# Five warm-up matmuls removed between the x half and the u half of the first k projection

## The chip, the cores and the metric

The kernel runs on all 8 cores of one Trainium2 chip, each with its own 2 of the 16 batch entries; no core talks to another. The time is the device time in microseconds of the slowest core. Weights are shared inputs that every core loads for itself.

## The reference

Three transformer parts follow each other on x (16, 128, 256) and a context u of the same shape. Cut to what matters:

```python
# L0: self attention; positions 0..127 and 128..255 have their own weights
for i, (s, e) in enumerate(((0, 128), (128, 256))):
    h = einsum('od,bdl->bol', Wqkv[i], x[:, :, s:e]) + einsum('od,bdl->bol', Winj[i], u[:, :, s:e])
q, k, v = split(concat(chunks, axis=2), 3, axis=1)           # 16 heads of 64
score = einsum('bndi,bndj->bnij', q + r_w_bias, k) / 8
x = norm(Wo @ (softmax(score) @ v) + bo + x)                  # over the model dimension
# L1: twice a cross attention over u with 16 heads of 128 and one bias key, then an MLP of 1024
x = x + cross_attention(layer_norm(x), u);  x = x + cross_attention(layer_norm(x), u)
x = x + gelu(layer_norm(x) @ w_fc1 + b_fc1) @ w_fc2 + b_fc2
```

So q, k and v of L0 are each a sum of two products, one on x and one on u.

## The kernel before, in words

Every engine has its own hand-written program, and semaphores tie them together. TensorE's program is what matters here.

L0 is worked through in 8 pairs of heads. For each pair TensorE projects k and q (`k0`, `q0`), forms the scores, transposes the probabilities, weights v and adds the output product. Weights come in pieces. Most of them go through a ring of four `raw` buffers and are split by ScalarE (`short_hi`, line 520) and VectorE or GpSimd (`short_lo`, lines 741 and 444) into two float32r parts, so that a product is three passes (lines 161 to 163). The first four pieces, k and q of pairs 0 and 1, are not split: they are loaded straight into unused parts of `v_sb` (`direct[0]` to `direct[3]`) and multiplied as plain float32 by `project_direct`. A float32 matmul stands in the trace as two records, so one half of such a projection, 2 matmuls of 256 columns, is a row of x4.

`project_direct` (from line 968) does one of these four jobs: wait for the piece (`direct_in`), two matmuls on X, two on u_raw (both line 979), all into one PSUM bank; the last one counts `proj_done`, on which ScalarE (`k0h`, `q0h`, lines 536 and 534) and then VectorE (`k0l`, `q0l`) wait. Only the first job waits for X and for u themselves: X ahead of its first matmul, u ahead of its third.

`keep_warm(count)` (line 1091) issues `count` matmuls of the constant tile `mean_w` by the constant tile `ones`, 128 columns each, into bank 3; nobody reads the result, and nobody counts them. It is called four times: 7 ahead of the first job (`WARM_UPS`), 5 within it between its X half and its u half (`WARM_LOAD`), 9 and 3 near the end.

The DMA queue of SyncE issues in this order: X, direct 0, u_raw, direct 1, small (biases and the identity), direct 2, direct 3, then four raw pieces of 512 KB, the first of which is v's. X, u_raw and the direct pieces are 256 KB each.

Behind the four direct jobs TensorE forms the scores of the first batch entry (`scores0`, line 1045, which read `k0` and `q0` of pair 0), then projects v from the first raw piece (lines 161 to 163, `short_lo` and `z_hi`).

Of the kernel before, what the change touches and what calls it, by code (L numbers as in the profile page):

```python
# [76 lines left out]
LONG = [x for x in RING if x[0] in HELD]  # L77
CROSS_PIECES = in_steps(SPLIT_CROSS[0], STEPS) + in_steps(SPLIT_CROSS[1], STEPS)
RAW_SLOTS, SHORT_SLOTS, LONG_SLOTS = 4, 5, 4
WARM_UPS, WARM_LOAD, WARM_NORM, WARM_TRANSPOSED = 7, 5, 9, 3  # L80
HI_ACT = 1024
LO_DVE = 448
LO_DVE_CROSS = 640
# [54 lines left out]
def piece_of(job):  # L138

    kind = job[0]  # L140
    if kind in ("k0", "q0"):
        return (kind[0], job[1]) if (kind[0], job[1]) in HALVES else ("qk", job[1])
    if kind == "v0":
        return job[:3]
    return ("qo", job[1], job[2] // 2) if kind == "Q" else ("kv", *job[1:])
# [26 lines left out]
def build(nc, d, out):  # L172
    with ExitStack() as ctx:
# [143 lines left out]
        def bank_of(n):  # L317

            return (PJ + TB)[n] if n < len(AHEAD) else PJ[n % 2]
# [648 lines left out]
        def _(pe):  # L968
            def project_direct(job):

                n, piece = JOB[job], piece_of(job)
                bank, w = bank_of(n), direct[DIRECT.index(piece)]
                pe.wait_ge(direct_in[DIRECT.index(piece)], 16)
                for src, moving in enumerate((X, u_raw)):
                    if n == 0:
                        pe.wait_ge((x_in, u_in)[src], 16)
                    for c in range(2):
                        cut = slice(256 * c + P * src, 256 * c + P * src + P)
                        ins = pe.matmul(bank[:, 256 * c:256 * c + 256], w[:, cut], moving[:, :, P * c:P * c + P],  # L979
                                        start=src == 0 and c == 0, stop=src == 1, skip_group_check=True)  # L980
                    if n == 0 and src == 0:

                        keep_warm(WARM_LOAD)
                ins.then_inc(proj_done, 1)

            def project(job):
# [104 lines left out]
            def keep_warm(count):  # L1091

                for _ in range(count):
                    pe.matmul(banks[3][:, 0:P], ones[:], mean_w[:], start=True, stop=True)
# [43 lines left out]
            for job in AHEAD:  # L1138
                project_direct(job)
# [201 lines left out]
```

## Time and profile before

| | us |
|---|---|
| runs of the kernel before | 252.56, 252.69, 281.02 |
| their median | 252.69 |
| the profiled execution | 252.12 |
| its span (slowest of 8 cores) | 250.2 |
| spans of the 8 cores | 248.0, 249.3, 248.6, 250.2, 250.2, 248.8, 249.5, 248.9 |

The span runs from a core's first to its last instruction. The profile's page shows core 3. Busy shares of its span: TensorE 96%, ScalarE 75%, VectorE 70%, GpSimd 41%. In the timeline a row is a run of like instructions: when the first starts and how long the run lasts, with the engine's idle time before it and what ended that in brackets. The ends of matmuls are modelled and overlap the next row a little; starts are exact.

### The profile page before, as it was taken

How to read it: one execution, taken by the hardware profiler on the slowest of the kernel's cores; microseconds unless marked ns; L12 is line 12 of the kernel's file. 1: busy time of each engine (PE TensorE's matmuls, PEld its weight loads, DVE VectorE, ACT ScalarE, POOL GpSimd, SP SyncE). 2: the span in 40 equal slices, each digit the busy share in tenths (PEclk: the TensorE clock that was granted, in tenths of full speed). 3: DMA queues.
4: the chain of work that ended last, by engine and by line, in shares of the span. 5: the costliest groups of instructions: out<-in, count | busy, mean ns of one | idle time of the engine just before them, and what ended most of it. 6: DMA issues, size and time to landing. Idle time of an engine off the chain costs nothing.

```text
span 250.2 us, 5643 instructions; the slowest of 8 cores (248.0 to 250.2 us)
## 1 busy us (share of the span) xinstructions
PE 241.1 (96%) x1952; PEld 220.6 (88%) x1952; DVE 176.4 (70%) x381; ACT 187.0 (75%) x489; POOL 103.0 (41%) x108
## 2 busy tenths in 40 slices
PE   7998999999999999999999999999999999998895
PEld 6886788778879879779899999999999999997895
DVE  1269688876879896749666767966956799964641
ACT  3288798786979897646887788966788899965480
POOL 0004647543326554322673434652277366620010
PEclk9999999999999999999999999999999999999999
DMA  6983352387220432533583632565544367400001
GB/s 141 306 250 100 115 170 86 96 167 118 88 85 3 128 113 98 128 127 91 161 231 108 179 141 103 156 184 94 125 162 168 95 199 211 47 4 0 0 3 42
DMA packets 10075, 30.17 MB, mean 121 GB/s; under 512 B 1120, under 2 KB 2880, under 8 KB 10048
## 3 DMA queue, kind: packets, MB, share of 16 engines
q1 hardware_dynamic: 9616, 28.25, 39.8%
q10 hardware_dynamic: 432, 1.57, 2.7%
q8 instruction: 16, 0.26, 0.5%
q14 instruction: 11, 0.09, 0.2%
HBM read 29.54 MB, written 0.28 MB: 119 GB/s over the span
## 4 chain that ended last, share of the span: by engine, by line
PE 67%; DVE 15%; ACT 9%; issue 4%; POOL 2%; DMA 2%; SPq 0%; DVEq 0%; ACTq 0%; POOLq 0%
PE bank L161 13%; PE bank L163 12%; PE bank L162 12%; PE bank L1199 5%; PE bank L1115 5%; PE bank L979 3%; DVE short_lo L741 3%; PE bank L1045 3%; PE bank L1070 3%; PE bank L1055 3%; PE bank L1106 3%; ACT pB L602 3%; ACT pA L602 2%; DVE pA L853 2%; DMA v_sb<-in_w_halves 2%
## 5 line engine op out<-in xcount | busy, mean ns | idle before, releaser
L444 POOL TENSOR_TENSOR short_lo<-raw,short_hi 128x576 fp32r<-128x576 f32 (+1 forms) x28 | 37.9, 1355 | 61.5 <-ACT short_hi L520 61.3
L467 POOL TENSOR_TENSOR v_sb<-v_sb,c_rsum 128x256 f32<-128x256 f32 x32 | 19.5, 611 | 31.8 <-DVE c_rsum L825 31.8
L520 ACT ACTIVATE short_hi<-raw 128x1024 fp32r<-128x1024 f32 x30 | 32.0, 1065 | 0.0
L741 DVE TENSOR_TENSOR short_lo<-raw,short_hi 128x448 fp32r<-128x448 f32 (+2 forms) x30 | 28.6, 954 | 2.1 <-ACT short_hi L520 1.9
L679 ACT ACTIVATE v_sb<-bank,c_nmax 128x129 f32<-128x129 f32 x64 | 23.0, 365 | 8.8 <-DVE c_nmax L931 8.2
L481 POOL TENSOR_TENSOR pB<-pB,rsumB 128x512 f32<-128x512 f32 x16 | 18.4, 1152 | 20.0 <-DVE pA L853 18.3
L444 POOL TENSOR_TENSOR long_lo<-raw,long_hi 128x384 fp32r<-128x384 f32 (+1 forms) x17 | 20.5, 1208 | 11.7 <-ACT long_hi L520 11.5
L161 PE MATMUL bank<-q0h,long_hi 128*128 128x256 f32 x64 | 20.6, 322 | 0.4 <-DVE v_sb L766 0.4
L928 DVE COPY v_sb<-bank 128x256 f32<-128x256 f32 x32 | 13.6, 425 | 9.9 <-PE bank L1106 9.0
L1199 PE MATMUL bank<-k_sb,v_sb 128*128 128x129 f32 x128 | 19.9, 277 | 0.2
L547 ACT ACTIVATE k_sb<-bank,small 128x256 f32<-128x256 f32 x32 | 13.5, 475 | 8.4 <-PE bank L163 8.1
L1115 PE MATMUL bank<-v_sb 128*128 128x128 f32 x128 | 19.5, 274 | 0.1
L673 ACT ACTIVATE av_hi<-bank,small 128x256 fp32r<-128x256 f32 x32 | 15.2, 476 | 5.8 <-PE bank L1115 4.7
L602 ACT ACTIVATE pA<-bank,nmaxA 128x256 f32<-128x256 f32 x32 | 15.0, 477 | 5.6 <-DVE nmaxA L841 5.6
L161 PE MATMUL bank<-c_lo,short_hi 128*128 128x256 f32 x64 | 19.1, 298 | 0.0
L161 PE MATMUL bank<-long_lo,av_hi 128*128 128x256 f32 x64 | 18.3, 286 | 0.4 <-DVE av_lo L817 0.4
L161 PE MATMUL bank<-short_lo,c_hi 128*128 128x256 f32 x64 | 18.4, 287 | 0.3 <-DVE short_lo L741 0.3
L741 DVE TENSOR_TENSOR long_lo<-raw,long_hi 128x640 fp32r<-128x640 f32 (+1 forms) x17 | 16.7, 983 | 2.6 <-ACT long_hi L520 2.6
L817 DVE SCALAR_TENSOR_TENSOR av_lo<-bank,small,av_hi 128x256 fp32r<-128x256 f32 x32 | 15.4, 480 | 4.3 <-ACT av_hi L673 3.8
L520 ACT ACTIVATE long_hi<-raw 128x1024 fp32r<-128x1024 f32 x17 | 18.0, 1060 | 0.0
L162 PE MATMUL bank<-q0h,long_lo 128*128 128x256 f32 x64 | 18.0, 281 | 0.0
L162 PE MATMUL bank<-c_hi,short_lo 128*128 128x256 f32 x64 | 18.0, 281 | 0.0
(166 smaller groups left out, 864.2 us busy)
## 6 DMA issues: line engine op xcount, KB each, us to landing
raw<-in_w SPq DMA_DIRECT2D x47, 512.0 KB, 4.0
v_sb<-in_w_halves SPq DMA_DIRECT2D x4, 256.0 KB, 6.0
v_sb<-shift_dram ACTq DMA_DIRECT2D x2, 512.0 KB, 5.2
u_raw<-in_out_biases SPq DMA_DIRECT2D x6, 128.0 KB, 7.7
shift<-shift_dram SPq DMA_DIRECT2D x1, 512.0 KB, 7.2
shift<-shift_dram ACTq DMA_DIRECT2D x1, 512.0 KB, 6.4
X<-in_x SPq DMA_DIRECT2D x1, 256.0 KB, 3.2
u_raw<-in_u SPq DMA_DIRECT2D x1, 256.0 KB, 5.1
```

What stands on the lines that cost most here:

```text
L161: pe.matmul(out, w_hi, m_lo, start=start, stop=False, skip_group_check=skip)
L162: pe.matmul(out, w_lo, m_hi, start=False, stop=False, skip_group_check=skip)
L163: return pe.matmul(out, w_hi, m_hi, start=False, stop=stop, skip_group_check=skip)
L444: pool.tensor_tensor(lo[:, cut], raw_of(piece)[:, cut], hi[:, cut].bitcast(F32), ALU.subtract).then_inc(split_lo_pool, 1)
L467: pool.tensor_tensor(cp[i][:, :, 0:P], cp[i][:, :, 0:P], factor, ALU.mult).then_inc(norm_done, 1)
L481: pool.tensor_tensor(probs[1][b][:], probs[1][b][:], factor, ALU.mult).then_inc(normB_done, 1)
L520: act.activation(hi[:, cut], raw_of(piece)[:, cut], ACT.Copy).then_inc(split_hi_act, 1)
L602: ins = act.activation(probs[x][b][:, it, :], pair_bank(s, x)[:, L * it:L * it + L], ACT.Exp, bias=nmax[x][:, b, it:it + 1], accum_out=sum ...
L679: ins = act.activation(cp[u % 3][:, b, :], SB[u % 2][:, 256 * b:256 * b + P + 1], ACT.Exp, bias=c_nmax[:, u % 3, b:b + 1], accum_out=c_sum ...
L741: dve.tensor_tensor(lo[:, cut], raw_of(piece)[:, cut], hi[:, cut].bitcast(F32), ALU.subtract).then_inc(split_lo_dve, 1)
L1115: ins = pe.matmul(weighted(u)[:, P * b:P * b + P], v_sb[:, b, P * (h - 3):P * (h - 3) + P], cpT[u % 2][:, b, :], start=True, stop=True)
L1199: ins = pe.matmul(SB[u % 2][:, 256 * b:256 * b + P + 1], q_sb[u % 2][:, b, :], k_sb[:, h - 1, b, :], start=True, stop=True)
```

## The change

The call of `keep_warm(WARM_LOAD)` within the first direct job is gone, and with it the constant. TensorE's program loses 5 matmuls, which are 10 records and as many weight loads; the programs of the other engines and the queues are the same.

```diff
-WARM_UPS, WARM_LOAD, WARM_NORM, WARM_TRANSPOSED = 7, 5, 9, 3
+WARM_UPS, WARM_NORM, WARM_TRANSPOSED = 7, 9, 3
...
                         ins = pe.matmul(bank[:, 256 * c:256 * c + 256], w[:, cut], moving[:, :, P * c:P * c + P],
                                         start=src == 0 and c == 0, stop=src == 1, skip_group_check=True)
-                    if n == 0 and src == 0:
-
-                        keep_warm(WARM_LOAD)
                 ins.then_inc(proj_done, 1)
```

## Rows read from the trace of the kernel before

**Rows 1.** The page: TensorE's line of part 1, and part 4 by engine.
```profile
PE 241.1 (96%) x1952; PEld 220.6 (88%) x1952; DVE 176.4 (70%) x381; ACT 187.0 (75%) x489; POOL 103.0 (41%) x108
PE 67%; DVE 15%; ACT 9%; issue 4%; POOL 2%; DMA 2%; SPq 0%; DVEq 0%; ACTq 0%; POOLq 0%
```

**Rows 2.** The table of cores: span, mean granted clock.
```profile
core 3: 250.2 us, clock 1.000
core 4: 250.2 us, clock 1.000
core 5: 248.8 us, clock 1.000
core 6: 249.5 us, clock 1.000
```

**Rows 3.** Timeline, TensorE, core 3: start us, us, what [idle before].
```profile
5.04 2.07 PE L979 MATMUL bank<-X,v_sb 128*128 128x256 f32 x4 [0.51 <-DMA v_sb<-in_w_halves]
6.90 2.34 PE L1094 MATMUL bank<-mean_w,ones 128*128 128x128 f32 x10
9.03 1.47 PE L979 MATMUL bank<-u_raw,v_sb 128*128 128x256 f32 x4
10.34 1.03 PE L979 MATMUL bank<-X,v_sb 128*128 128x256 f32 x4
...
15.62 0.39 PE L1045 MATMUL bank<-k0l,q0h 64*128 64x256 f32 x2
```

**Rows 4.** The same of core 4.
```profile
5.87 2.07 PE L979 MATMUL bank<-X,v_sb 128*128 128x256 f32 x4 [1.35 <-DMA v_sb<-in_w_halves]
7.74 1.83 PE L1094 MATMUL bank<-mean_w,ones 128*128 128x128 f32 x10
9.41 1.03 PE L979 MATMUL bank<-u_raw,v_sb 128*128 128x256 f32 x4
...
15.54 0.39 PE L1045 MATMUL bank<-k0l,q0h 64*128 64x256 f32 x2
```

**Rows 5.** The same of core 5.
```profile
5.41 1.13 PE L979 MATMUL bank<-X,v_sb 128*128 128x256 f32 x4 [0.89 <-DMA v_sb<-in_w_halves]
6.38 1.28 PE L1094 MATMUL bank<-mean_w,ones 128*128 128x128 f32 x10
7.87 1.13 PE L979 MATMUL bank<-u_raw,v_sb 128*128 128x256 f32 x4 [0.21 <-DMA u_raw<-in_u]
...
14.11 0.39 PE L1045 MATMUL bank<-k0l,q0h 64*128 64x256 f32 x2
```

**Rows 6.** The same of core 6.
```profile
4.32 1.88 PE L979 MATMUL bank<-X,v_sb 128*128 128x256 f32 x4
6.03 1.28 PE L1094 MATMUL bank<-mean_w,ones 128*128 128x128 f32 x10
8.37 1.13 PE L979 MATMUL bank<-u_raw,v_sb 128*128 128x256 f32 x4 [1.06 <-DMA u_raw<-in_u]
...
14.61 0.39 PE L1045 MATMUL bank<-k0l,q0h 64*128 64x256 f32 x2
...
15.83 0.50 PE L161 MATMUL bank<-short_lo,z_hi 128*128 128x512 f32 x1 [0.24 <-DVE short_lo L741]
```

**Rows 7.** Timeline, ScalarE, core 3: when u_raw is first read.
```profile
6.83 0.63 ACT L585 ACTIVATE u_hi<-u_raw 128x512 fp32r<-128x512 f32 x1 [2.26 <-DMA u_raw<-in_u]
```

**Rows 8.** Timeline, TensorE, core 1: the u half.
```profile
7.60 1.13 PE L979 MATMUL bank<-u_raw,v_sb 128*128 128x256 f32 x4 [0.27 <-DMA u_raw<-in_u]
```

**Rows 9.** Timeline, ScalarE, core 6: the first split.
```profile
13.46 1.06 ACT L520 ACTIVATE short_hi<-raw 128x1024 fp32r<-128x1024 f32 x1 [1.44 <-DMA raw<-in_w]
```

**Rows 10.** Stretches of core 0's end: busy time per engine, then granted clock.
```profile
246.00:247.80 1.80, 0.00 (x0) 0.00 (x0) 0.00 (x0) 0.00 (x0) 0.00 (x0) 1.00 0.43 146
247.90:248.00 0.10, 0.00 (x0) 0.00 (x0) 0.00 (x0) 0.00 (x0) 0.00 (x0) 0.61 0.00 0
```

## The prediction

> **What bounds the kernel now.** I began with the page: the chain of work that ended last is two thirds TensorE, and TensorE is busy nearly all of the span [rows 1]. So whatever delays TensorE at the start should arrive at the end. The table of cores tests that, since the reported time is that of the slowest core: cores 3 and 4 are the slowest with 250.2 us, core 6 has 249.5 and core 5 has 248.8 [rows 2]. Then I read TensorE's matmuls in order of time on single cores. The first score matmul (line 1045) starts at 15.62 us on core 3, 15.54 on core 4 and 14.11 on core 5 [rows 3 to 5], and span less that start is 234.6, 234.7 and 234.7 us. Behind the first scores all cores do the same thing at the same pace, and a microsecond of difference there is a microsecond at the end. Core 6 starts its scores at 14.61 and ends at 249.5, which is 234.9: it waits 0.24 us more for the first split weights [rows 6]. The changed place, some 10 us into the kernel, therefore lies on the path of the slowest core.
>
> Now look at what makes cores 3 and 4 slow. The four records of the first product with X take 2.07 us there, and 1.13 us on core 5 [rows 3 to 5]; the ten records of the five warm-up matmuls take 2.34 us on core 3, 1.83 on core 4 and 1.28 on core 5. That is TensorE's clock: the lower level, 1.2 GHz, on cores 3 and 4, the upper, 2.4 GHz, on core 5 (the granted-clock column reads 1.00 here on all of them, so the level is read from durations). When does it rise on the slow ones? On core 3 the u part takes 1.47 instead of 1.03 us; a loss of 0.44 us at half speed is 0.88 us of low clock, so it rose at 9.03 + 0.88 = 9.9 us. On core 4 the warm-ups lost 1.83 - 1.28 = 0.55 us, so it rose at 7.74 + 1.1 = 8.8 us. Both had idled just ahead of X (0.51 and 1.35 us, waiting for weights), and from the first X matmul to the rise TensorE worked without a pause for 4.9 and 3.0 us. Core 6 had no idle time ahead of X, and its clock rose within the X product. Which cores are caught is partly chance: core 5 idled 0.89 us at the same place and was already at the upper level.
>
> Beside such a sentence the Trainium skill can be put (TensorE: Matmul & The Clock Gate, Part 1): it says that the slow level is the default, that activity releases it, and that the point of the rise varies from run to run of one kernel. The trace agrees, with rises from within the X product (core 6) to 9.9 us (core 3) in one execution.
>
> **The change, part by part.** It removes five matmuls of 128 columns, ten records, and adds and moves nothing. The wait for u that stood behind them now stands directly behind the X product.
>
> *What is saved.* From the start of the warm-ups to the start of the u part are 9.03 - 6.90 = 2.13 us on core 3 and 9.41 - 7.74 = 1.67 us on core 4 [rows 3, 4]. Was u there? On core 3 ScalarE begins to read it at 6.83 us [rows 7], before the X product is through, so u follows at once and there is no gap. But the 2.13 us aren't all won: the low level stays until 9.9 us all the same, and now it is real work that runs slowly. The u part and the three direct products behind it take 14.11 - 7.87 = 6.24 us at the upper level (core 5, from u to the first scores). Core 3 would start u at 6.90, be low for 3.0 us, losing 1.5 us, and start its scores at 6.90 + 6.24 + 1.5 = 14.64 instead of 15.62: 1.0 us gained. Core 4: 7.74 + 6.24 + 0.55 = 14.53 instead of 15.54, again 1.0 us. In the execution shown, core 6 would then be the slowest, at 249.5.
>
> *What isn't saved.* On three of eight cores (1, 5, 6) TensorE waits for u in spite of the warm-ups and starts the u part at 7.60, 7.87 and 8.37 us [rows 5, 6, 8]. There the five matmuls lie in a wait, and removing them gives nothing.
>
> *What is lost.* This is the term on which I decide. Take a core that is at the lower level at X, as 3 and 4 are, and whose u comes as late as on 1, 5 and 6. An X product that begins at 5.41 as on core 5 and takes 6.90 - 5.04 = 1.86 us at the lower level is through at 7.27, and TensorE then idles 0.6 us until 7.87; with core 6's u it idles longer still. Before, the warm-ups filled that gap, up to 2.13 us of it. Core 3 idled 0.51 us ahead of X and had to work 4.9 us more for its rise, core 4 idled 1.35 and worked 3.0 more. If a gap of that size now stands behind X, the stretch of unbroken work begins again at u, with the rise 3.0 to 4.9 us behind it, and half of that is lost: 1.5 to 2.45 us. The scores then start at 7.60 + 6.24 + 1.5 = 15.3 us at the earliest and at 8.37 + 6.24 + 2.45 = 17.1 at the latest; with the mean u of the three cores, 7.95, and the mean loss, 1.98, at 16.2. Against 15.62 that is 0.6 us later for the slowest core (-0.3 to +1.5). No row shows such a gap behind X at the lower level, so a cost of nothing is the lower bound: then the rise comes as before and the core gains.
>
> How often do the two meet? Two of eight cores here kept the low level through X, three of eight had a late u. If these are independent, a core has both with 2/8 x 3/8 = 9%, and one of eight has it in 1 - 0.91^8 = 54% of executions. The time is set by whichever core is caught.
>
> The rule of the Trainium skill that bears on this stands in the same page, section "Loop structure matters more than you think": a wait for a DMA between bursts of matmuls lets the engine fall to its lower level, so bursts belong back to back. It speaks against this change. The same page (Part 1) puts the whole cost of the ramp below 1% of a typical span; an estimate by that figure would keep the change under 2.5 us in either direction.
>
> Nothing else moves: VectorE's and ScalarE's orders are as before. Only the memory transfers could hold an earlier TensorE back. On core 6 the first split waits for raw weights until 13.46 us, and its product starts 15.83 - 13.46 = 2.37 us later [rows 6, 9]. That is a floor of its own for core 6, and another reason why the gain stops there.
>
> **The rivals.**
> *The gain comes through* (faster side). No core has both misfortunes; 3 and 4 gain 1.0 us each and core 6, bound by u and by raw weights, becomes the slowest at 249.5: 0.7 us less. It decides where u arrives before a low X product ends, or where the gap is too short to matter. For it speaks that core 3 and core 4 both had u in time; against it that three others hadn't.
> *Nothing changes.* The slowest core is at the upper level and waits for u anyway, so its time is unchanged, within 0.2 us. Against it speaks that the two slowest are at the lower level.
> *The clock falls on a core that had it* (slower side). Core 6 would idle from the end of X, about 6.0 us, to 8.37: 2.3 us. In the execution shown it idled 1.06 us there and the next products still took 1.13 us, the upper level. But core 0 at its end, with no matmul after 246 us, shows a granted clock of 1.00 until 247.8 and of 0.61 in the last tenth [rows 10]. So a fall after some 2 us of idling can't be excluded. The price would be that of the lost term, 1.5 to 2.45 us on core 6, thus scores at 16.1 to 17.1 and 0.5 to 1.4 us more at the end.
>
> **How the numbers follow.** The sum is made against the profiled execution, 252.12 us with a span of 250.2, so 1.9 us lie around it. The median of the runs is 252.69. I take the change of the slowest core, +0.6, onto the median: 253.3 us. Chances: the late rise 0.55, the gain 0.25 (252.0 us), nothing 0.12 (252.7), the fall 0.06 (253.7), something that no row shows 0.02. The range reaches from a full 1.0 us of gain, 251.7, to the latest scores, 17.06 us or 1.4 us more, 254.1; the forecast's own part of it is 252.4 to 254.1. Every case stays far inside 2% (5 us), about what a measurement of this kernel can tell from no change, so: faster by over 2% 0.01, within 2% 0.97, slower by over 2% 0.02.
>
> **What would show it.** In the changed profile the u part follows the X product on line 979 directly, or a wait "until DMA u_raw" stands ahead of it. Right would be: a slowest core whose X product takes about 2.07 us, then an idle gap of over half a microsecond, then products of the direct weights that still take over 1.7 us each, scores behind 15.8 us, and span less start of the scores again 234.6 to 235. If no core starts its scores behind 15.0 us, the gain came through. Wrong altogether would be a difference that arises behind the first scores, since all cores keep their distance there now.

## The result: 0.4% slower, and the profile after

| | before | after |
|---|---|---|
| median of 22 runs each, us | 252.80 | 253.87 |
| ratio to before, 95% interval | | 1.0038 [1.0023, 1.0053] |
| profiled execution, us (its span) | 252.12 (250.2) | 254.80 (252.9) |

In some executions, one of the 22 of after among them (280.60 us), all cores of a die run longer at a lower clock whatever the kernel, and ratios and counts here leave those out.

The profiled execution of after is its longest but for that one, 0.9 us above its median, so it shows the mechanism large. The table of cores of the changed kernel answers to [rows 2]:

```profile
core 0: 250.1 us, clock 0.993
core 1: 252.5 us, clock 0.986
core 2: 249.7 us, clock 1.000
core 3: 251.5 us, clock 1.000
core 4: 252.9 us, clock 0.987
core 5: 249.3 us, clock 1.000
core 6: 251.0 us, clock 1.000
core 7: 252.4 us, clock 0.986
```

Three of the four slowest cores (1, 4, 7) have a mean granted clock below 0.99, where before every core read 1.000. TensorE's timeline on core 4, the slowest, to be read against [rows 3, 4]:

```profile
1.17 3.17 PE L1091 MATMUL bank<-mean_w,ones 128*128 128x128 f32 x14 [1.17 <-POOL ones L432]
4.36 1.13 PE L979 MATMUL bank<-X,v_sb 128*128 128x256 f32 x4
9.92 2.07 PE L979 MATMUL bank<-u_raw,v_sb 128*128 128x256 f32 x4 [4.43 <-DMA u_raw<-in_u]
11.78 1.91 PE L979 MATMUL bank<-X,v_sb 128*128 128x256 f32 x4
13.49 1.41 PE L979 MATMUL bank<-u_raw,v_sb 128*128 128x256 f32 x4
14.73 1.03 PE L979 MATMUL bank<-X,v_sb 128*128 128x256 f32 x4
...
18.28 0.39 PE L1042 MATMUL bank<-k0l,q0h 64*128 64x256 f32 x2
```

The X half takes 1.13 us, so the clock was up. Then TensorE idles 4.43 us for u, and the u half, which is as much work, takes 2.07 us: the clock has fallen. The stretches of this core say when (us, then busy time of TensorE, weight loads, VectorE, ScalarE and GpSimd, then granted clock, share of the DMA engines, GB/s):

```profile
4.20:7.40 3.20, 1.26 (x6) 0.68 (x4) 0.63 (x1) 0.00 (x0) 0.00 (x0) 1.00 0.90 186
7.50:14.20 6.70, 4.28 (x10) 3.48 (x11) 1.39 (x2) 1.23 (x2) 0.00 (x0) 0.50 1.01 305
14.30:20.00 5.70, 5.70 (x35) 4.69 (x34) 2.68 (x4) 3.84 (x5) 0.00 (x0) 1.00 0.49 164
```

The clock is at 1.2 GHz from about 7.5 to 14.2 us. At the upper level the scores would have started at 9.92 + 6.24 = 16.16; they start at 18.28, so 2.1 us went to the clock and 0.5 us, against the 15.62 of [rows 3], to a u that landed late in this execution. Span less start of the scores is 252.9 - 18.28 = 234.6 us, as before, and it is 234.6 or 234.7 on all eight cores: the difference arises ahead of the first scores and is carried through. Cores 1 and 7, whose clock also was up at X, wait 1.82 and 1.21 us for u and start their scores at 17.87 and 17.74; with u at 8.83 and 8.56 that is a loss of 2.8 and 2.9 us, the largest of this profile. On core 0 (u at 7.54, scores at 15.47) it is 1.7.

The other way to lose stands on core 3, whose clock was still low at X and whose u came late:

```profile
5.36 2.07 PE L979 MATMUL bank<-X,v_sb 128*128 128x256 f32 x4 [0.84 <-DMA v_sb<-in_w_halves]
8.49 2.08 PE L979 MATMUL bank<-u_raw,v_sb 128*128 128x256 f32 x4 [1.06 <-DMA u_raw<-in_u]
10.36 1.91 PE L979 MATMUL bank<-X,v_sb 128*128 128x256 f32 x4
12.07 1.42 PE L979 MATMUL bank<-u_raw,v_sb 128*128 128x256 f32 x4
...
16.87 0.39 PE L1042 MATMUL bank<-k0l,q0h 64*128 64x256 f32 x2
```

The scores start 16.87 - 8.49 = 8.4 us behind u instead of 6.24: 2.1 us lost. Core 2 shows what the change saves where u is there in time: no idle time behind X, and scores at 15.07, against 15.62 and 15.54 on the low cores of before. But such a core isn't always saved: core 6 is low at X too and has no idle time behind it, but X starts only at 6.31 (weights) and the clock is low until 12.3 us, so its scores start at 16.35. Core 2:

```profile
4.88 2.07 PE L979 MATMUL bank<-X,v_sb 128*128 128x256 f32 x4 [0.36 <-DMA v_sb<-in_w_halves]
6.77 2.08 PE L979 MATMUL bank<-u_raw,v_sb 128*128 128x256 f32 x4
```

Core 6, then core 7 from u on:

```profile
6.31 2.07 PE L979 MATMUL bank<-X,v_sb 128*128 128x256 f32 x4 [1.79 <-DMA v_sb<-in_w_halves]
8.18 1.91 PE L979 MATMUL bank<-u_raw,v_sb 128*128 128x256 f32 x4
...
16.35 0.39 PE L1042 MATMUL bank<-k0l,q0h 64*128 64x256 f32 x2
...
8.56 2.08 PE L979 MATMUL bank<-u_raw,v_sb 128*128 128x256 f32 x4 [1.21 <-DMA u_raw<-in_u]
...
17.74 0.39 PE L1042 MATMUL bank<-k0l,q0h 64*128 64x256 f32 x2
```

A profile is one execution; the spans and clocks of all runs tell how often. A core that fell reads below 1: the 6.7 us at half clock of core 4 are 3.35 / 252.9 = 0.013, hence its 0.987, and 0.993 is about half as long. A clock that merely rises late still reads 1.000, as on cores 2, 3, 5 and 6. Over 21 runs of after, 168 core executions: 57 had fallen, and their mean span is 250.9 us at 0.993 (51 of them) and 252.5 us at 0.986 (6), against 249.8 us for the others. The slowest core had fallen in 12 of the 21 runs. In the 63 runs of the kernel before that stand beside the experiments, 504 core executions, 11 had, and each of the 11 was the slowest core of its run.

Falls aren't the whole loss. In the other 9 of the 21 runs the slowest core had not fallen, and its span was 251.5 to 252.5 us. If the fallen cores are left out of every run, the median of the slowest span goes from 251.9 to 251.2 us; in the kernel before it is 250.6 to 250.8 on the three chips. So a rough estimate from these spans gives falls somewhat over half of the loss. That the rest is the late rise of core 3 and core 6 is likely, not shown: a clock that rises late can't be counted without a profile.

### The profile page after: what moved, and what is told of

It reads as the page before. It is cut to its first block, busy times and chain, and to the rows that moved or that the text cites. A ratio compares the mean times of both kernels' runs of the same rounds, so it can differ in the third digit from the quotient of the medians.

```text
span 252.9 us, 5623 instructions; the slowest of 8 cores (249.3 to 252.9 us)
## 1 busy us (share of the span) xinstructions
PE 239.7 (95%) x1942; PEld 218.8 (87%) x1942; DVE 176.2 (70%) x381; ACT 186.9 (74%) x489; POOL 103.0 (41%) x108
## 4 chain that ended last, share of the span: by engine, by line
PE 66%; DVE 15%; ACT 9%; issue 4%; DMA 3%; POOL 1%; SPq 0%; DVEq 0%; ACTq 0%; POOLq 0%
PE bank L161 12%; PE bank L163 12%; PE bank L162 12%; PE bank L1196 5%; PE bank L1112 5%; PE bank L979 3%; DMA u_raw<-in_u 3%; DVE short_lo L741 3%; PE bank L1042 3%; PE bank L1067 3%; PE bank L1052 3%; PE bank L1103 3%; ACT pB L602 3%; ACT pA L602 2%; DVE pA L853 2%
```

## The experiments

All ratios are to runs of the kernel before on the same chip, and different chips served for different rows, so two ratios compare only roughly. "Fallen" counts core executions with a mean granted clock below 0.996, 8 to a run: 16 are two runs, 32 are four.

| kernel | matmuls ahead, between | ratio [95%] | fallen |
|---|---|---|---|
| before | 7, 5 | 1 | 11 of 504 |
| after | 7, 0 | 1.0038 [1.0023, 1.0053] | 57 of 168 |
| wait for u, then the five | 7, 5 | 1.0071 [1.0050, 1.0091] | 11 of 32 |
| no wait for u in the first projection | 7, 0 | 1.0000 [0.9974, 1.0026] | 6 of 64 |
| ten between | 7, 10 | 1.0032 [1.0020, 1.0044] | 0 of 40 |
| no matmuls ahead either | 0, 0 | 1.0040 [1.0021, 1.0059] | 0 of 88 |
| u half held back | 7, 0 | 1.0093 [1.0066, 1.0120] | 28 of 48 |
| u half held back, front filled | 12, 0 | 1.0060 [1.0017, 1.0104] | 7 of 16 |
| the five ahead of X | 12, 0 | 0.9964 [0.9950, 0.9978] | 0 of 32 |
| the same, another chip | 12, 0 | 0.9971 [0.9949, 0.9993] | 0 of 72 |
| ten ahead, five between | 10, 5 | 0.9997 [0.9970, 1.0024] | 1 of 88 |
| twelve ahead, five between | 12, 5 | 0.9992 [0.9958, 1.0026] | 1 of 96 |
| sixteen ahead | 16, 0 | 0.9987 [0.9959, 1.0014] | 0 of 40 |
| u on ScalarE's queue | 12, 0 | 1.0060 [1.0031, 1.0089] | 24 of 80 |

**Is it the work, or that it fills the wait?** The five stay, but behind the wait for u:

```diff
                         pe.wait_ge(x_in, 16)
...
                     if n == 0 and src == 0:
+                        pe.wait_ge(u_in, 16)
                         keep_warm(WARM_LOAD)
```

> The five warm-up matmuls stand between the halves as in the kernel before, but the wait for u stands ahead of them instead of behind them. Theory (the removed matmuls mattered only because they kept TensorE at work while u was on its way): the idle gap is that of the changed kernel, with its low clock, and the five matmuls now lie on the path as well, 1.1 us at the upper and 2.1 us at the lower level: about 3 us above the kernel before, 2 above the changed one (ratio 1.010 to 1.013). Rival (so much TensorE work ahead of the u part raises the clock, wherever it stands): within 1 us of the kernel before (ratio under 1.004).

Slower than before, and by the middle value slower than after too (the two intervals just touch), with a third of the cores fallen, as in after. So the same five matmuls, where they fill no wait, don't protect. But the size was 0.7%, neither the 1.0 to 1.3 of the theory nor below the rival's 0.4. The theory charged the five in full; a reason for less, argued from one core and not tested, is that where the clock is low they take their share of the slow time that real work would else have had. On core 4 of this run the low stretch lies mostly under them, and the u half behind is partly up again:

```profile
5.84 1.13 PE L980 MATMUL bank<-X,v_sb 128*128 128x256 f32 x4 [1.40 <-DMA v_sb<-in_w_halves]
7.59 2.48 PE L1095 MATMUL bank<-mean_w,ones 128*128 128x128 f32 x10 [0.61 <-DMA u_raw<-in_u]
9.85 1.63 PE L980 MATMUL bank<-u_raw,v_sb 128*128 128x256 f32 x4
11.32 1.03 PE L980 MATMUL bank<-X,v_sb 128*128 128x256 f32 x4
```

**Take the wait away.**

```diff
-                for src, moving in enumerate((X, u_raw)):
-                    if n == 0:
+                for src, moving in enumerate((X, X if n == 0 else u_raw)):
+                    if n == src:
```

> The changed kernel, but the first projection multiplies X where it should multiply u (this part of the computation is replaced), so that nothing waits for u there; the second projection waits for it, behind two halves more of work. Theory (the loss is the idle gap between the halves): the clock does not fall on any core, the slowest cores are those that were at the lower level at X, and they are 0.7 to 1.0 us faster than before: ratio 0.996 to 0.998. Rival (transfers that land later, or raw weights, make the loss): the time stays that of the changed kernel, ratio 1.003 or more.

By the middle value the loss of after is gone (the two intervals just overlap), but the gain of 0.2 to 0.4% that was expected isn't there, and the clock still fell in 6 of 64 core executions. The wait moved: the second projection needs weights that land later than u, and TensorE idles there instead. Core 2, the slowest of this profile, is one where the clock then fell; core 6 idled longer, ahead of X and here, and kept it:

```profile
4.55 2.60 PE L979 MATMUL bank<-X,v_sb 128*128 128x256 f32 x8
9.19 2.06 PE L979 MATMUL bank<-X,v_sb 128*128 128x256 f32 x4 [2.03 <-DMA v_sb<-in_w_halves]
...
5.54 1.99 PE L979 MATMUL bank<-X,v_sb 128*128 128x256 f32 x8 [1.01 <-DMA v_sb<-in_w_halves]
9.74 1.13 PE L979 MATMUL bank<-X,v_sb 128*128 128x256 f32 x4 [2.22 <-DMA v_sb<-in_w_halves]
```

In 6 of 8 runs the slowest core was a fallen one. So it doesn't matter for which transfer TensorE waits, only that it idles; and since no transfer was moved, transfers that land later can't be the loss as far as it is gone.

**Make the gap longer, then fill the front.** Both kernels wait for the second weights ahead of the u half, the first with 7 and the second with 12 matmuls ahead of X:

```diff
                         pe.wait_ge((x_in, u_in)[src], 16)
+                        if src == 1:
+                            pe.wait_ge(direct_in[1], 16)
```

> The changed kernel with a longer gap behind X on purpose: the u half of the first projection also waits for the weights of the second one, which land 0.2 to 1.5 us behind u. Theory (the clock falls on cores whose gaps ahead of X and behind it together are long): more cores with a granted clock of 0.993 or 0.986 than in the changed kernel, at least four of eight in the profile, and 1 to 2 us above the changed kernel, ratio to before 1.006 to 1.012. Rival (the length of the gap doesn't matter once there is one; the first products of the second projection then wait no more): ratio 1.003 to 1.005.

> The kernel with the u half held back until the second weights have landed, which cost 0.9% with 7 matmuls in front, but with 12 in front. Theory (what brings the clock down is the sum of the idle times ahead of X and behind it, so filling the first protects against the second): few cores at 0.993, none at 0.986, and at least 1.5 us faster than with 7 in front: ratio to before 0.998 to 1.003. Rival (the gap behind X alone brings the clock down): a quarter of the cores or more at 0.993 or 0.986 again, ratio 1.006 or more.

The longer gap costs 0.9%, more than twice what the change costs, with over half of the core executions fallen, as its theory had it. With the front filled it costs 0.6%: a little less, with two intervals that overlap, and only two runs of it. In number the rival of the second expectation is met: the gap behind X is enough by itself. In the profile with the filled front the X half takes 1.03 to 1.27 us, so no core is low throughout X, and the three longest gaps (1.99, 2.06 and 2.23 us) brought the clock down, the others, up to 1.77 us, didn't. Cores 1 and 6:

```profile
6.45 1.04 PE L981 MATMUL bank<-X,v_sb 128*128 128x256 f32 x4
9.55 1.73 PE L981 MATMUL bank<-u_raw,v_sb 128*128 128x256 f32 x4 [2.06 <-DMA v_sb<-in_w_halves]
11.08 1.91 PE L981 MATMUL bank<-X,v_sb 128*128 128x256 f32 x4
...
6.19 1.03 PE L981 MATMUL bank<-X,v_sb 128*128 128x256 f32 x4
8.99 1.10 PE L981 MATMUL bank<-u_raw,v_sb 128*128 128x256 f32 x4 [1.77 <-DMA v_sb<-in_w_halves]
```

With 7 in front, core 4 of the run above (five behind the wait) fell with 1.40 us idle ahead of X and only 0.61 behind it, which would fit if idle time on both sides added up. It is not so simple: core 6 of the run without a wait for u kept its clock with 1.01 us ahead and 2.22 behind, and core 2 of the same execution lost it with no idle time ahead and 2.03 behind.

**What the seven ahead are worth once the five are gone.**

```diff
-WARM_UPS, WARM_NORM, WARM_TRANSPOSED = 7, 9, 3
+WARM_UPS, WARM_NORM, WARM_TRANSPOSED = 0, 9, 3
```

> The changed kernel without the 7 warm-up matmuls ahead of X too, so that no matmul comes ahead of the first projection. Theory (what counts is unbroken work ahead of the u half): the clock is low at X on every core and rises 3 to 5 us behind the start of the u part, so all cores lose 1.5 to 2.5 us as the late ones of the changed kernel do, and none falls: the slowest core is no later than in the changed kernel by more than 1 us, ratio to before 1.003 to 1.008. Rival (the matmuls ahead help all cores whatever comes behind): ratio above 1.010.

Nothing that shows, for the slowest core: 1.0040 against the 1.0038 of after. No core falls, since none had risen; every core is low at X and the ones with a late u stay low long. Core 6 is the slowest, at 252.5 us:

```profile
4.39 2.04 PE L979 MATMUL bank<-X,v_sb 128*128 128x256 f32 x4 [4.39 <-DMA v_sb<-in_w_halves]
8.79 2.08 PE L979 MATMUL bank<-u_raw,v_sb 128*128 128x256 f32 x4 [2.36 <-DMA u_raw<-in_u]
10.66 1.91 PE L979 MATMUL bank<-X,v_sb 128*128 128x256 f32 x4
12.37 1.91 PE L979 MATMUL bank<-u_raw,v_sb 128*128 128x256 f32 x4
14.07 1.25 PE L979 MATMUL bank<-X,v_sb 128*128 128x256 f32 x4
```

**More between.** `WARM_LOAD` 5 to 10:

> Ten matmuls instead of five between the halves of the kernel before. Theory (the gap counts and nothing else): the wait for u is gone on nearly every core, no core falls below a mean granted clock of 0.999, but the cover is longer than the wait on the cores that set the time: 1.1 us more at the upper and 2.1 at the lower level, less the waits: 0.5 to 1.5 us slower than before, ratio 1.002 to 1.006. Rival (five were too few, and the kernel before still loses by falls of the clock): faster than before, ratio under 0.999.

As the theory had it: nothing falls (the lowest mean clock is 0.998), and it is 0.3% slower, since the ten run past the arrival of u. On its slowest core (251.9 us) they take 3.33 us, and the u half follows without a wait, while ScalarE began to read u 2.5 us earlier:

```profile
7.88 3.33 PE L1094 MATMUL bank<-mean_w,ones 128*128 128x128 f32 x20
8.53 0.63 ACT L585 ACTIVATE u_hi<-u_raw 128x512 fp32r<-128x512 f32 x1 [4.19 <-DMA u_raw<-in_u]
11.05 1.03 PE L979 MATMUL bank<-u_raw,v_sb 128*128 128x256 f32 x4
```

**The five ahead of X instead.**

```diff
-WARM_UPS, WARM_NORM, WARM_TRANSPOSED = 7, 9, 3
+WARM_UPS, WARM_NORM, WARM_TRANSPOSED = 12, 9, 3
```

> The five matmuls are moved ahead of the X half: 12 ahead of it, none between the halves. The gap ahead of X is filled nearly everywhere, the gap behind it isn't. Theory A (only a late rise costs time, on cores that idle ahead of X and again behind it): every core is at the upper level when it reaches u, so faster than before by up to 1 us, ratio 0.996 to 1.000. Theory B (the clock falls again behind X on cores that wait some 2 us for u, 1.7 to 3.4 us lost): cores with a mean granted clock of 0.993 or 0.986 as in the changed kernel, ratio 1.002 to 1.006.

> The kernel with 12 warm-up matmuls ahead of X and none between, once more and beside the three others, to see whether it beats both kernels on another occasion. Theory (12 in front keep TensorE at work until X's weights are there, so the clock is up at X on nearly every core and a wait for u seldom brings it down): ratio 0.995 to 0.998, hardly a core at 0.993. Rival (four fast runs of it were luck): ratio 0.999 to 1.002.

Theory A and the theory of the second run are met: faster than before by 0.3 to 0.4% on two chips, with both intervals below 1 (4 and 9 runs), and no core fallen in 104; after, at 1.0038, lies well above both intervals. The slowest core of its first profile, 250.3 us:

```profile
1.17 4.42 PE L1091 MATMUL bank<-mean_w,ones 128*128 128x128 f32 x24 [1.17 <-POOL ones L432]
5.42 1.03 PE L979 MATMUL bank<-X,v_sb 128*128 128x256 f32 x4
9.31 1.13 PE L979 MATMUL bank<-u_raw,v_sb 128*128 128x256 f32 x4 [2.86 <-DMA u_raw<-in_u]
10.28 1.03 PE L979 MATMUL bank<-X,v_sb 128*128 128x256 f32 x4
```

The 12 matmuls last until the weights are there; X takes 1.03 to 1.17 us on all 16 cores of the two profiles, where four of eight were wholly or partly low before (2.07 twice, 1.88 and 1.54 us). The wait for u is 2.86 us here and the clock survives it, while 2.06 us brought it down above: the length of one gap doesn't decide alone.

**Amounts around it.** `WARM_UPS, WARM_LOAD` of 10, 5 and of 12, 5, and 16 ahead with none between:

> The kernel before with 10 instead of 7 warm-up matmuls ahead of the X half, and its 5 between the halves. Theory (the gap ahead of X, left open by the kernel before, costs it a late rise on two of eight cores, and the gap behind X is covered): 0.5 to 1.0 us faster than before, ratio 0.996 to 0.998, as the run with 12 ahead and none between, no granted clock below 0.999. Rival (with the clock up at X, the five between are only a cost where u is there): slower than that run by 0.5 to 1 us, ratio 0.999 to 1.001.

> 12 warm-up matmuls ahead of X and also the 5 between the halves. Theory (with the front filled, the five between protect against nothing and cost up to 1.1 us where u is there, nothing where TensorE waits for u, as on the slowest cores of the run with 12 ahead): 0 to 0.7 us slower than 12 ahead and none between, ratio to before 0.996 to 1.000. Rival (they still save falls of the clock): faster than without them, ratio under 0.995.

> 16 warm-up matmuls ahead of X, none between. Theory (the matmuls in front should end when X's weights land, 4.3 to 6.4 us in the profiles; 12 end at 5.5 to 6.7): the four more, 0.9 us at the upper level, start X up to 0.9 us later where its weights were there, and are free where the core then waits for u: 0 to 0.6 us slower than 12 ahead, ratio to before 0.996 to 1.000. Rival (more cover in front still pays): faster than 12 ahead, ratio under 0.995.

None of the three can be told from before or from 12 ahead; all hardly fall (2 of 224). The ratio with 10 ahead, 0.9997, lies where its rival had it; the other two, 0.9992 and 0.9987, lie where their theories had them, but each interval reaches past 1. That the five between are superfluous once 12 stand ahead is likely, not shown.

**Bring u earlier.** 12 ahead, and u's DMA first on ScalarE's queue:

```diff
-            sp.dma_start(u_raw[:], d["u"].rearrange("b d l -> d b l")).then_inc(u_in, 16)
...
+            act.dma_start(u_raw[:], d["u"].rearrange("b d l -> d b l")).then_inc(u_in, 16)
             act.wait_ge(const, 1)
```

> 12 warm-up matmuls ahead of X and none between, and u_raw's DMA issued at the start of ScalarE's queue beside X's instead of third in SyncE's. Theory (with the clock up at X, the slowest cores are those that wait longest for u, 2.9 us in the run with 12 ahead): u lands about 1 us earlier, and the slowest core is 0.3 to 1 us faster than with 12 ahead alone: ratio to before 0.992 to 0.996. Rival (all transfers share the same engines, so the first weights land later by what u wins): the same as 12 ahead alone, 0.996, or slower.

The theory missed: slower than before, as its rival allowed. u is there at once on every core, but the first weights pay for it. On four cores X starts at 6.1 to 6.6 us, and they end at 247.8 to 248.6 us, among the best of all; on the other four, cores 1, 3, 5 and 7, it starts at 8.1 to 8.8. Cores 2 and 3:

```profile
6.08 1.13 PE L979 MATMUL bank<-X,v_sb 128*128 128x256 f32 x4 [0.21 <-DMA v_sb<-in_w_halves]
...
8.60 1.71 PE L979 MATMUL bank<-X,v_sb 128*128 128x256 f32 x4 [2.39 <-DMA v_sb<-in_w_halves]
10.10 1.91 PE L979 MATMUL bank<-u_raw,v_sb 128*128 128x256 f32 x4
```

Core 3 falls and ends at 252.1 us. The gap moved from behind X to ahead of it and cost 0.6%, with 24 of 80 fallen.

The spans of all ten runs show a pattern. In each of the pairs 0 and 1, 2 and 3, 4 and 5, 6 and 7 one core is early and the other late, in every run: the earlier ends at 249.1 us or before (248.3 in the mean), the later at 249.3 or behind (251.4 in the mean), and which of the two is early changes from run to run. In the 9 runs of the same kernel with u in third place the means are 248.9 and 249.7.

## Why the prediction was right, and where it was not

The forecast, 253.3 us in a range of 251.7 to 254.1 and slower by 0.6 us, met a median of 253.87 and a loss of 1.07 us. Part of that is luck: in over half of the runs the slowest core lost its time by a fall, which the sum left out, and a fall costs about as much as the term that the sum was made of. In the profiled execution the sign named for being right isn't there: the slowest core's X half takes 1.13 us, not 2.07, and the core that fits the working, core 3, is only the fourth slowest. Its steps:

- *The start is carried to the end* held: 234.6 or 234.7 us from the first scores to the end on every core after, 234.6 on core 4.
- *What is saved* held on one of the three cores that were low at X and had no gap behind it: core 5 starts its scores at 14.62, against the 14.5 to 14.6 of the working. Cores 2 and 6 start at 15.07 and 16.35. Their clock stayed low for 5.8 and 6.0 us from the start of X, not 3.0 to 4.9, and core 6 had its first weights only at 6.31 us: without any gap behind X it is later than the 15.62 of before.
- *A core low at X with a late u rises 3.0 to 4.9 us behind u and loses 1.5 to 2.45* held on core 3, the one such core of the profile: the rise comes 4.4 us behind u, and 2.1 us are lost. With no matmul ahead, where no core falls, the loss is 0.4% as well.
- *The clock falls on a core that had it* is the step that failed. The prediction had it as a rival with 0.06, for core 6 alone. It was seen in 57 of 168 core executions of after and on the slowest core in 12 of 21 runs. The working had looked at one gap, 1.06 us in [rows 6], that did no harm, and at the idle end of core 0 in [rows 10]; it had not asked what a gap behind X does to cores 1 and 5, which had also idled 0.56 and 0.89 us ahead of X. The price, 1.5 to 2.45 us, was near but too narrow (1.7 on core 0, 2.1 on core 4, 2.8 and 2.9 on cores 1 and 7), and the frequency was far off.
- *How late u comes* was taken from one execution, up to 8.37 us; the next profile had 9.92. The latest scores, 17.1 us in the working, were 18.28 on core 4, 17.87 on core 1 and 17.74 on core 7. The median stayed in the range, the profiled execution (254.80) did not.
- *54% of executions* was too low for the same reason: there are two ways to be caught, and by a fall alone 20 of the 21 runs have at least one core that is.

The rule of the Trainium skill (TensorE: Matmul & The Clock Gate, section "Loop structure matters more than you think") that a wait between bursts lets the engine fall bears on it: the trace agrees, with the granted clock of 0.50 on core 4 from within its wait of 4.43 us on.

## What to carry to other kernels

Filler matmuls are worth what they cover: put as many as reach to the arrival of the first real operand, and count them against the arrival times of all cores and several executions, since the slowest core sets the time. Read the duration of a matmul of known shape on every core, not only the granted clock, because a clock that hasn't risen yet reads 1.00, as on core 3 of after, where the X half takes 2.07 us. Before a filler is taken out, ask on each core what TensorE would wait for there, and what it had already idled just before.

## What was not expected

- The best place for the five is not where they were: 12 ahead and none between is 0.3 to 0.4% faster than 7 and 5.
- Whether a gap brings the clock down isn't decided by its length: 2.06 us did (with 12 ahead), 2.86 us did not. Nor by the sum ahead of X and behind it: 1.40 and 0.61 us did, 1.01 and 2.22 did not. What decides between them stays open.
- With u's DMA of 256 KB on a second queue beside X's, the first weights landed some 2 us later on half of the cores and not on the others, and in all ten runs the two cores of each pair 0 and 1 to 6 and 7 split into an early and a late one. That the two cores of a pair take something from each other fits this and isn't shown; why it happens with u first stays open.
